# Loads and stores in one DMA queue, two units at a time, in a block-attention kernel on eight cores

## What was changed

The stores move from ScalarE's queue to SyncE's. After the loads of the first eight units, SyncE goes through the units two at a time: it issues the four half stores of both, each when VectorE has finished that half, and then the four half loads into the same slots, each when its slot's store has landed. ScalarE issues nothing to DMA any more.

```diff
+    PHASE = 2
@@ sync engine
+            def store(u, h):
+                sp.dma_start(dram_part(out, u, h), slot_part(u, h)).then_inc(out_stored[u % SLOTS][h], 16)
@@
             for u in range(1, SLOTS):
                 for h in range(HALVES):
                     load(u, h)
-            for u in range(SLOTS, UNITS):
-                for h in range(HALVES):
-
-                    sp.wait_ge(out_stored[u % SLOTS][h], times(u - SLOTS))
-                    load(u, h)
+            for first_unit in range(0, UNITS, PHASE):
+                phase = range(first_unit, first_unit + PHASE)
+                for u in phase:
+                    for h in range(HALVES):
+                        sp.wait_ge(out_kept, kept_before(u, h + 1))
+                        store(u, h)
+                for u in phase:
+                    for h in range(HALVES):
+                        if u + SLOTS < UNITS:
+                            sp.wait_ge(out_stored[u % SLOTS][h], times(u))
+                            load(u + SLOTS, h)
@@ scalar engine
-            def store(u, h):
-                act.wait_ge(out_kept, kept_before(u, h + 1))
-                act.dma_start(dram_part(out, u, h), slot_part(u, h)).then_inc(out_stored[u % SLOTS][h], 16)
@@ scalar engine, the loop over u
-                if u:
-                    store(u - 1, 0)
                 if u + 2 < UNITS:
                     keep(u + 2, 0, 2)
                 if u + 1 < UNITS:
                     exponential(u + 1)
-                if u:
-                    store(u - 1, 1)
                 if u + 2 < UNITS:
                     keep(u + 2, 2, 3)
-            for h in range(HALVES):
-                store(LAST, h)
```

## The computation

```python
# x: (4, 64, 504, 504) float32; C1 = 16, LBS = 8, BS = 4
y = einsum('oc,bchw->bohw', w_ptg, x) + b_ptg        # 48 channels: q, k, g
y = pad(y)                                           # height and width to 512
y = pixel_unshuffle(y, 8); yb = blocks of 4x4 tokens # each token 16*64 channels
qn, qt, g = split(yb, 3)
sa = softmax(einsum('bik,bjk->bij', qn, qt), axis=2) # 16 x 16 in each block
o = einsum('bij,bjc->bic', sa, g)
out = einsum('oc,bchw->bohw', w_out, unshuffled o) + b_out
return out + x
```

## The kernel as it stood

| | before |
|---|---|
| time, median of 2 runs | 209.54 us (209.01 to 210.08) |
| the profiled execution's own time | 207.25 us |
| its span, slowest core (all: 202.3 to 205.7) | 205.7 us |
| PE, DVE, ACT busy | 177.1, 137.6, 77.6 us |
| HBM read, written | 32.79 MB, 32.57 MB |
| mean granted TensorE clock by core | 0.952 to 0.983 |

### Its profile

One profiled execution on the slowest core, in us unless ns is written; L12 is line 12 of the kernel. 1 busy time (PEld: TensorE's weight loads), 2 busy tenths in 40 slices (PEclk: granted clock), 3 DMA queues, 4 the chain that ended last, 5 costly groups with the idle time before them and its releaser, 6 DMA issues.

```text
span 205.7 us, 5325 instructions; the slowest of 8 cores (202.3 to 205.7 us)
## 1 busy us (share of the span) xinstructions
PE 177.1 (86%) x2087; PEld 57.0 (28%) x2087; DVE 137.6 (67%) x240; ACT 77.6 (38%) x158; POOL 2.5 (1%) x12
## 2 busy tenths in 40 slices
PE   6197999999999999999999999897999977968620
PEld 1023232424232323233332324131232313333100
DVE  0003157979796979787887878864787568797780
ACT  2045745353535354444443534333243344511000
POOL 1000000000000000000000000000000200000000
PEclk9859999999999999999999999997999999999955
DMA  4899999999999999999999999999999999999985
GB/s 142 229 305 308 309 329 348 305 386 307 306 338 320 333 301 336 329 326 318 338 304 316 320 317 323 322 318 323 326 321 317 344 354 400 351 353 354 329 370 201
DMA packets 9527, 65.69 MB, mean 319 GB/s; under 512 B 1184, under 2 KB 1312, under 8 KB 5408
## 3 DMA queue, kind: packets, MB, share of 16 engines
q1 hardware_dynamic: 4896, 32.79, 56.6%
q10 hardware_dynamic: 4608, 32.57, 39.8%
HBM read 32.79 MB, written 32.57 MB: 318 GB/s over the span
## 4 chain that ended last, share of the span: by engine, by line
PE 43%; DMA 33%; DVE 14%; issue 4%; ACT 2%; DVEq 0%; ACTq 0%; SPq 0%
PE PS L355 25%; DMA out<-X 16%; DMA X<-x 14%; DVE X L311 10%; PE PS L409 7%; PE PS L388 5%; PE PS L369 4%; DMA par<-params 4%; DVE OF L299 3%; PE PS L375 1%; ACT QKG L215 1%; DVE GT L294 1%; ACT QKG L220 0%; ACT QKG L217 0%; DVEq L48 0%
## 5 line engine op out<-in xcount | busy, mean ns | idle before, releaser
L355 PE MATMUL PS<-X,par 128*32 128x512 f32 (+2 forms) x768 | 97.2, 610 | 9.2 <-DMA X<-x 4.7
L311 DVE SCALAR_TENSOR_TENSOR X<-PS,par,X 128x512 f32<-128x512 f32 (+2 forms) x128 | 84.3, 722 | 0.0
L220 ACT ACTIVATE QKG<-PS,par 128x496 f32<-128x496 f32 (+1 forms) x84 | 57.1, 681 | 70.8 <-PE PS L355 68.3
L294 DVE STREAM_TRANSPOSE GT<-QKG 128x1024 f32<-128x1024 f32 x16 | 19.9, 1246 | 35.2 <-ACT QKG L217 18.1
L409 PE MATMUL PS<-OF,par 32*128 32x512 f32 (+2 forms) x256 | 36.3, 629 | 4.6 <-DVE X L311 3.7
L355 PEld LDWEIGHTS PS<-X,par 128*32 128x32 f32 x768 | 19.4, 111 | 63.3 <-issue 61.5
L299 DVE STREAM_TRANSPOSE OF<-PS 128x1024 f32<-128x1024 f32 x16 | 20.0, 1248 | 5.6 <-PE PS L388 5.6
L369 PE MATMUL PS<-QKG 128*64 128x64 f32 x512 | 19.2, 225 | 4.1 <-issue 2.5
L388 PE MATMUL PS<-GT,PT 32*32 32x256 f32 x512 | 21.8, 393 | 0.1
L369 PEld LDWEIGHTS PS<-QKG 128*64 128x64 f32 x512 | 16.6, 137 | 17.6 <-issue 17.6
L409 PEld LDWEIGHTS PS<-OF,par 32*128 32x128 f32 x256 | 10.5, 182 | 13.3 <-issue 12.9
(11 more groups left out here) (14 smaller groups left out, 15.3 us busy)
## 6 DMA issues: line engine op xcount, KB each, us to landing
X<-x SPq DMA_DIRECT2D x16, 1024.0 KB, 28.7
out<-X ACTq DMA_DIRECT2D x16, 1024.0 KB, 23.8
X<-x SPq DMA_DIRECT2D x14, 992.0 KB, 28.6
out<-X ACTq DMA_DIRECT2D x14, 992.0 KB, 25.3
X<-x SPq DMA_DIRECT2D x2, 768.0 KB, 27.2
out<-X ACTq DMA_DIRECT2D x2, 768.0 KB, 5.9
par<-params SPq DMA_DIRECT2D x1, 160.0 KB, 10.7
par<-params SPq DMA_DIRECT2D x1, 51.5 KB, 7.8
```

The lines of the kernel that those rows point to most:

```text
L220: nc.scalar.activation(kept, made, ACT.Identity, bias=bias[:, kind:kind + 1]).then_inc(qkg_kept, 1)
L294: nc.vector.transpose(GT[:, g, :, :, :].rearrange("p q c f -> p c q f"), QKG[:, G, g, :, :].rearrange("p c (q t) -> p c q t", q=TILES)).th ...
L311: nc.vector.scalar_tensor_tensor(out=place, in0=made, scalar=bias[:, OUT_BIAS:OUT_BIAS + 1], in1=place, op0=ALU.add, op1=ALU.add).then_inc ...
L355: mm = nc.tensor.matmul(PS[quarter(r), proj_bank(u, j), 0:row_size(u)], W[:, kind, :], slot_rows(u, h, r, 1), start=True, stop=True)
```

## Expected

DMA traffic was taken as the bound: 10 us start, 98 us loads, 91 us stores and some 2 us for turns and completion gave a 201 us span against 205.7. The predicted time was 205.0 us, from 199 to 215.

## Measured

Slower: a run takes 2.3% more time than it did.

The change made the kernel slower: 214.73 us (median of 11 runs, 211.62 to 215.34) against 208.61 us (median of 10), a ratio of 1.0234 with a 95% interval from 1.0185 to 1.0283. Repeated later, it took 213.98 against 208.28 us, a ratio of 1.0269 (1.0224 to 1.0315).

The account below looks back on a forecast made before the run.

Parts of the forecast that it names:

- traffic bounds: Whole kernel: the core moves 65.4 MB and its 16 DMA engines are busy in 100 or 101% of every stretch.
- TensorE is fed better: TensorE's waits: the 4.7 us in which it waited for x should go, as the last load lands earlier.
- the rates of long stretches: Loads alone at 315 GB/s (10 to 30 us), stores alone at about 360 after 165.49 us, against 318 mixed.
- the sum: Whole span: 10 us start, 98 us of loads, 91 us of stores, some 2 us for turns and last completion: 201 us.
- some 2 us for turns of direction and the last completion: Allowance over the whole span for switching between stores and loads and for the final completion: some 2 us together.
- The last load should land near 156 us: End of the loads: the last one was to land near 156 us in place of 165.49.
- The named way to the other side: One queue overlaps packets less than two; some 15 turns cost 1 us each: about 219 us. Slower had chance 0.22.

## Afterwards

### Why the prediction was wrong

The forecast was 205.0 us, a gain of about 2%; the kernel takes 214.73 us against 208.61, a ratio of 1.0234 (1.0185 to 1.0283).

**The main cause.** The kernel's time is that of its DMA traffic, and grouping it lowered the rate. Each turn from four half stores (4 MB) to loads leaves a hole: 416 GB/s for the first 4 us of stores, then 215 GB/s for 6 us, then 276 GB/s among the loads. Stores with their hole made 310 GB/s (55 to 68 us) and the loads behind them 302 (68 to 82 us), and from 56 to 160 us the core shown moved 303 GB/s where the mixed traffic had moved 323. By 150 us the cores had moved 46.5 MB on average instead of 47.6. That the grouping costs the larger part of the time is shown by two kernels. With stores and loads in turn by halves, in the same one queue, the rate was 322 GB/s and the ratio 1.0107 (1.0042 to 1.0171). With half as many turns the hole moved from 62 to 68 us (349 GB/s there) to 72 to 80 us (233), behind the first load issued at 71.86, and the ratio was 1.0102 (1.0069 to 1.0136). So the grouping accounts for 1.3 to 1.6 points of a loss of 2.3 to 2.7% (the change repeated had 1.0269); about 1% is left whose cause is not shown. With all computing left out the holes stayed (228 GB/s), but they cost no time there.

**Right: traffic bounds, and TensorE is fed better.** The DMA engines were busy throughout, TensorE's wait for x fell from 4.7 to 1.8 us, and the computing ended at about 195 us instead of about 200. None of it helped, since 16 half stores were queued in one group from 154.65 us on and took until 213.3.

**Right: the rates of long stretches, though one row was misread.** Loads alone had been put at 315 GB/s and stores alone at 360; the first loads ran at 322 to 335 and the stores at the end at 356 and 343. But the 360 came in part from a row of the kernel before (370 GB/s, 165 to 180 us) in which the loads had not ended. 165.49 us, taken for the landing of the last load, is that of the last load on the chain of waits. The last load of all was issued at 149.2 us and landed 26.5 us later, at 175.7; and from 165 to 180 us the queue of the loads still moved 0.91 MB:

```profile
X<-x SPq DMA_DIRECT2D x1, 768.0 KB, 26.5
```

```profile
q1 hardware_dynamic: 176, 0.91, 18.0%
```

Stores alone are the 353 GB/s from 180 to 190 us; with these the sum would be 2 us longer, so this was not what failed. The Trainium skill's page "HBM Reference", section "Specifications (TRN2)", gives about 358 GB/s for each core when both of a pair stream; the stores at the end agree. The 416 GB/s at the start of a burst lie above it, but with the hole that follows the stores make 310.

**The step that failed: using those rates for short bursts, with "some 2 us for turns of direction and the last completion".** By the forecast's rates a cycle of 4.13 MB out and 4.13 MB in should take 11.5 and 13.1 us, together 24.6, and the four cycles 98.4. From the landing of the last of the first loads to that of the last load of all (mean of the 16 DMA engines, 55.3 and 162.8 us on the core shown) they took 107.5, 9.1 us more; this is what the turns cost. In the first cycle the larger part is the stores', 310 GB/s with their hole and not 360; the loads made 302 and not 315. The last completion, in the same 2 us, cost 5.4 by itself: the slowest engine landed its part of the last store at 213.3 us, the mean of the 16 was 207.9. The forecast had measured each rate, as it thought, where a direction ran alone for ten microseconds or more, and no row of the kernel before had a turn in it: there the stores crept in beside the loads.

**"The last load should land near 156 us".** It landed at 162.8 by the mean of the engines and at 164.9 on the slowest, 11 us earlier than before the change (175.7) but too late for the sum. The 16 half stores that were left, some 16 MB, then took 45.1 us by the mean, as the sum had it. So the 12.6 us between the forecast's sum for the span, 201, and the span, 213.6, are 6.8 that were there when the loads were in and 5.4 of the slowest engine, with some 0.4 of rounding and of the end.

**Missed: the end.** A sum of bytes over a rate gives the mean of the 16 DMA engines, and the kernel waits for the slowest. Before, the last store waited for computing and the engines came level: its first landing was at 202.8 and its last at 204.2 us (means of the eight cores). In the repeated change they were 203.4 and 208.6. Of the 4.3 us between the two last landings, half is the mean and half this spread. The slowest core also fell behind the others: it took 212.4 us where the cores' mean was 209.5, before 206.7 and 204.9, and it was one of the even-numbered cores, which took 211.4 on average where the odd-numbered took 207.5 (before 205.4 and 204.3). A sum for one core shows none of this.

**The named way to the other side had the right place and the wrong reason.** It said that one queue overlaps less and that each of 15 turns costs 1 us, for 219 us. But the queue is not to blame for the rate: in one queue, with stores and loads in turn, it was 322 GB/s, in two queues 323. With computing left out, one queue took 1.0051 and 1.0058 of the time of the kernel before, two queues 1.0049. The Trainium skill's page "DMA: Bandwidth & Descriptors", section "Issuing engines are not separate DMA queues", says that transfers issued by different engines run on the same 16 DMA engines and interleave; these three numbers agree. Nor do the DMA engines run dry while a load waits for a store's last landing: their busy share in the hole was 1.02, and with more transfers queued behind that store the hole stayed (201 GB/s) and the ratio was 1.0408, part of that from 13.3 us of waits for x. Nor is a turn's price the fixed 1 us: with twice as many turns, half as long, the ratio was 1.0166 (1.0108 to 1.0225), not more than the change's.

**What stays open.** Why the rate falls at a turn was not isolated; stores that are accepted faster than they can be kept up (416 against about 350 GB/s) and must be made good when reading begins would fit, but it was only argued. With computing left out the bursts cost the same 1 MB by 150 us (47.4 against 48.5), yet not the time, since the slowest engine ended at 202.4 us with bursts and 202.8 without: why the slowest engine suffers only with computing beside it is not known, nor whether the chip has a part in it, as the change itself was not run on that one. Why the even-numbered cores lose more is not known. And about 1% remains even with stores and loads in turn from the start (1.0086, 1.0057 to 1.0116), with no hole; this kernel still has its stores in the queue of the loads, so a small cost of the one queue is not ruled out.

### What to carry to other kernels

A rate read from a long stretch of one direction does not hold for bursts of a few megabytes: look for a row that has a turn in it, or allow for one. Where traffic is the bound, leaving loads and stores mixed was the best of what was tried here, in two queues or, within about 1%, in one; judge a reordering by the bytes moved by a given time. For the end of such a kernel, look at the spread of the last landings over the DMA engines as well as at the mean rate, since work that waits for computing hides a spread that a backlog of stores lays open.

### What was not expected of the hardware

- All 16 engines read as busy (share 1.02) while the rate was 215 GB/s: from 62 to 68 us the packets of about 8 KB took 632 ns on average, against 317 ns from 56 to 60 us. The busy share tells nothing of the rate here.
- Stores ran at 409 to 421 GB/s for the first 4 us of a burst, in the change and in the kernels with the same first loads that went through one queue (405 with the loads two halves behind in bursts of four), and at 349 from 62 to 68 us where the burst was twice as long.
- Loads ran slower after a burst of stores (276 GB/s from 72 to 80 us, 302 over the whole group) than at the start of the kernel (335), with transfers of the same size.
- A single core's DMA engines drift apart by several microseconds: the landings of one half store were up to 10 us apart in the change (112.54 to 123.00 us). They drift in the kernel before as well (up to 11 us for a half load); only its last store finds them level.
- Bursts set neighbouring cores apart: even-numbered cores took 3.9 us longer than odd-numbered ones in the repeated change, 1.1 us before, and 0.1 us with stores and loads in turn by halves.
